# A graph-network kernel: one-hot duplicate matrices and target rows of edge tiles made one tile later, and another order of the first loads

**Profile.** One profiled execution on the slowest core, in us unless ns is written; L12 is line 12 of the kernel. 1 busy time (PEld: TensorE's weight loads), 2 busy tenths in 40 slices (PEclk: granted clock), 3 DMA queues, 4 the chain that ended last, 5 costly groups with the idle time before them and its releaser, 6 DMA issues.

```text
span 2418.9 us, 50665 instructions
## 1 busy us (share of the span) xinstructions
PE 2316.9 (96%) x13720; PEld 2029.9 (84%) x13720; DVE 1934.0 (80%) x5816; ACT 1151.4 (48%) x2664; POOL 1222.8 (51%) x999
## 2 busy tenths in 40 slices
PE   5999989999999979999999999989999999999996
PEld 4888777888888868888888888879999999999996
DVE  4777767777777767777777777769999999999997
ACT  3333333333333322222222222228888888888786
POOL 3224555444444323333333333336877777777787
PEclk9999999999999989999999999999999999999998
DMA  9996776677533333333333334336877777777784
GB/s 345 410 401 180 210 205 200 210 222 241 153 86 72 74 85 87 87 87 86 83 83 81 83 87 139 87 101 235 282 256 269 261 262 264 259 266 259 265 281 144
DMA packets 178172, 452.66 MB, mean 187 GB/s; under 512 B 23850, under 2 KB 82762, under 8 KB 178054
## 3 DMA queue, kind: packets, MB, share of 16 engines
q1 hardware_dynamic: 134470, 396.21, 47.1%
q0 software_dynamic: 40864, 52.68, 12.2%
q10 hardware_dynamic: 2720, 2.62, 0.3%
HBM read 259.02 MB, written 192.42 MB: 187 GB/s over the span
## 4 chain that ended last, share of the span: by engine, by line
PE 63%; DVE 22%; issue 10%; POOL 2%; DMA 2%; SPq 1%; DVEq 1%; ACT 0%; POOLq 0%; ACTq 0%
PE psM L620 54%; DVE cst L1146 6%; DVE dst_row L1124 5%; DVE psM L1115 4%; PE psT L594 3%; PE psT L569 3%; DVE dst_row L1131 2%; DVE psS L1157 2%; PE psS L583 1%; PE psS L581 1%; POOL agg L487 1%; DVE loA L883 1%; DVE loB L883 1%; DMA dst_row<-in_dst_dram 1%; DVE cnr L1137 1%
## 5 line engine op out<-in xcount | busy, mean ns | idle before, releaser
L986 DVE SCALAR_TENSOR_TENSOR xg<-psM,cw,xg 128x256 f32<-128x256 f32 x1568 | 684.6, 478 | 352.9 <-PE psM L620 352.5
L620 PE MATMUL psM<-basis_hi,hiA 128*128 128x512 f32 x1960 | 796.6, 406 | 25.5 <-DVE loA L883 25.5
L620 PE MATMUL psM<-basis_hi,loA 128*128 128x512 f32 x1960 | 778.9, 397 | 0.0
L620 PE MATMUL psM<-basis_lo,hiA 128*128 128x512 f32 x1960 | 775.7, 396 | 0.0
L487 POOL DMA_INDIRECT agg<-magg,sidx x156 | 248.3, 1592 | 717.8 <-ACT magg L767 477.9
L620 PEld LDWEIGHTS psM<-basis_hi,hiA 128*128 128x128 f32 x1960 | 370.5, 189 | 96.9 <-issue 25.2
L620 PEld LDWEIGHTS psM<-basis_hi,loA 128*128 128x128 f32 x1960 | 370.6, 189 | 89.1
L620 PEld LDWEIGHTS psM<-basis_lo,hiA 128*128 128x128 f32 x1960 | 372.7, 190 | 67.7
L736 ACT ACTIVATE xg<-psM,cw 128x256 f32<-128x256 f32 x392 | 164.7, 471 | 368.9 <-DVE xg L1096 225.3
L544 POOL TENSOR_TENSOR xg<-dst_row,xg 128x512 f32<-128x512 f32 x196 | 253.1, 1292 | 165.3 <-DVE dst_row L1131 165.1
L664 PE MATMUL psM<-hiA,loop_hi 128*128 128x256 f32 x784 | 240.9, 307 | 21.0 <-issue 21.0
(11 more groups left out here) (100 smaller groups left out, 4291.9 us busy)
## 6 DMA issues: line engine op xcount, KB each, us to landing
xg<-in_x_dram SPq DMA_DIRECT2D x196, 512.0 KB, 5.5
agg<-agg_init SPq DMA_DIRECT2D x194, 512.0 KB
basis_raw<-agg SPq DMA_DIRECT2D x98, 512.0 KB, 6.6
dst_row<-agg SPq DMA_DIRECT2D x98, 512.0 KB, 4.2
out_dram<-xg SPq DMA_DIRECT2D x97, 512.0 KB, 4.8
pre_e<-xg SPq DMA_DIRECT2D x98, 128.0 KB, 4.0
xg<-pre_e SPq DMA_DIRECT2D x98, 128.0 KB, 2.8
dst_row<-in_dst_dram SPq DMA_DIRECT2D x10, 625.0 KB, 12.1
```

The costliest lines, as they stand in the source:

```text
L620: last = pe.matmul(psM[b][:], h[:, k % 2, kh * P:(kh + 1) * P], w[:, kh, b * W2:(b + 1) * W2], start=(n == 0), stop=(n == 3 * KH - 1))
L986: dve.scalar_tensor_tensor(out=acc[:, s, j], in0=psM[b][:, j * D:(j + 1) * D], scalar=cw[:, s, n + 2:n + 3], in1=acc[:, s, j], op0=ALU.mul ...
```

**Timings so far.**

- time, median of 3 runs: 2420.01 us (2419.51 to 2420.33)
- the profiled execution: its time, its span: 2421.01 us, 2418.9 us
- TensorE matmul busy: 2316.9 us, 96% of the span
- VectorE busy: 1934.0 us, 80%
- ScalarE busy: 1151.4 us, 48%
- GpSimd busy: 1222.8 us, 51%
- chain of work that ended last: PE 63%, DVE 22%, issue 10%, POOL 2%, DMA 2%
- granted TensorE clock, mean: 0.985 of full speed

**Reference program.**

```python
h = jnp.maximum(_layernorm(x), 0.0)
enorm = exp(-0.1 * td / (td.max() + 1e-8))      # td = max(current_time - edge_weight, 0)

def _rgcn_layer(h, basis, comp, loop_w, bias, src, dst, etypes, enorm):
    hsrc = h[src]                               # 12500 x 256
    coef = comp[etypes]                         # 12500 x 10
    msg = sum(coef[:, b:b + 1] * (hsrc @ basis[b]) for b in range(10))
    msg = msg * enorm
    agg = segment_sum(msg, dst, num_segments=N)
    return agg + bias + h @ loop_w

h_init = h
h = relu(_rgcn_layer(h, basis1, comp1, loop_w1, bias1, ...))
h = relu(_rgcn_layer(h, basis2, comp2, loop_w2, bias2, ...))
return x + layernorm(h + h_init) * ln_g + ln_b
```

**Change tried.** Three things. In both edge stages `same_e`, `count_e`, `detour_e` and `index_e` of a tile are put into the next tile's turn of VectorE's list, at the same places there; the wait for the broadcast list `dst_row` goes from before tile 0 to just before the first `same_e`, in tile 1's turn. On GpSimd the iota of the spare rows' numbers goes from behind the first three coefficient gathers to the front, before the first row gathers. On the DMA queue the ten transfers of `dst_row` (625 KB each) are issued before the four of the bias, and the four of `g_bc` and `b_bc` (128 KB each) at tile 2 and no longer before the first two tiles of x.

```diff
@@ sync: the first loads @@
             load_weights(0, loop_w1)
             load_list(dst_i, dst, s_dst)
-            load_bias(0, bias1)
             for part in range(ROW_PARTS):
                 load_dst_row(part)
-            for j in range(2):
-                sp.dma_start(g_bc[:, j, :], flat(ln_g).to_broadcast([P, D])).then_inc(s_gb, 16)
-                sp.dma_start(b_bc[:, j, :], flat(ln_b).to_broadcast([P, D])).then_inc(s_gb, 16)
+            load_bias(0, bias1)
             for k in range(2):
                 load_stat_x(0, k)
...
                 if t == 2:
+                    for j in range(2):
+                        sp.dma_start(g_bc[:, j, :], flat(ln_g).to_broadcast([P, D])).then_inc(s_gb, 16)
+                        sp.dma_start(b_bc[:, j, :], flat(ln_b).to_broadcast([P, D])).then_inc(s_gb, 16)
                     sp.wait_ge(s_loop_lo, 1)
                     load_weights(1, loop_w2)
@@ gpsimd @@
+            pool.iota(spare[:], pattern=[[0, ET]], base=N, channel_multiplier=1,
+                      allow_small_or_imprecise_dtypes=True).then_inc(s_fill, 1)
             pool.wait_ge(s_src, 16 * 3)
             for t in range(3):
                 gather_rows(0, t)
...
             for t in range(3):
                 gather_coefs(t)
-            pool.iota(spare[:], pattern=[[0, ET]], base=N, channel_multiplier=1,
-                      allow_small_or_imprecise_dtypes=True).then_inc(s_fill, 1)
             pool.wait_ge(s_fill, 1)
@@ vector: before the edge tiles, and a tile's turn @@
                     weigh(0, 0, 0, 0)
-                    dve.wait_ge(s_dst_row, 16 * ROW_PARTS)
...
+                        if before:
+                            if l == 0 and isinstance(t, int) and t == 1:
+                                dve.wait_ge(s_dst_row, 16 * ROW_PARTS)
+                            same_e(t - 1, 1 - s)
                         if here:
-                            same_e(t, s)
                             combine(t, s, 1)
                         if before:
                             lo_messages(t - 1, 1 - s)
                         if next2:
                             measure_e(t + 2, (k + 2) % TE, it + (k + 2) // TE)
-                        if here and l == 0:
-                            count_e(t, s)
+                        if before and l == 0:
+                            count_e(t - 1, 1 - s)
                         if here:
                             combine(t, s, 2)
                         if next2:
                             aggregate_e(t + 2)
-                        if here and l == 0:
-                            detour_e(t)
+                        if before and l == 0:
+                            detour_e(t - 1)
                         if next1:
                             lo_e(t + 1, 1 - s)
-                        if here and l == 0:
-                            index_e(t)
+                        if before and l == 0:
+                            index_e(t - 1)
                         if here:
                             combine(t, s, 3)
```

**Predicted.** The prediction took TensorE to bound the edge stages almost without a gap, leaving only the start to change. From 2420.01 us, a summed saving of 5 us gave 2415.0 us, range 2410.8 to 2418.2.

**After the run.** New time over old: 1.0035, so close to no change.

The change made the kernel slower: 2426.36 us median of 9 runs (2421.92 to 2431.79), against 2417.37 us (2416.3 to 2420.33) for the kernel before on the same chip. The ratio is 1.0035, 95% interval 1.0024 to 1.0045; by the medians it is +9.0 us. In a later session the same kernel took 2421.12 us beside 2417.31, ratio 1.0010 (0.9999 to 1.0021): the sign held, though that interval just reaches 1, and the size did not. The 2420.01 us from which the forecast started was the median of three runs; of nine it is 2417.37.

A forecast was written before the change was run, and what follows sets the result against it.

The forecast's parts named there:

- TensorE runs almost without a gap in the edge stages, so the steady tiles should not change: Edge stages: VectorE has spare time in every tile, so moved comparisons leave steady tiles and round ends unchanged.
- What can change is the start: Tiles 0 and 1: without both VectorE waits tile 1 starts near 32 us, alone 8 us or about 9.5.
- The next stop: End of tile 0's turn: VectorE stops again for the statistics of x, with about 4 us of work after it.
- near 43: Tile 1's fifth bank on TensorE: predicted to start near 43 us instead of 48.46.
- about 38: Statistics of x in tile 0's turn: predicted time in us, instead of 41.14.
- the sum: Whole start: 5 us saved; 3.5 if x comes at 39.5 us, 8 if at 35.
- earlier by perhaps 2 to 4 us: Load of x: moving the 0.5 MB of g and b from before it brings it in that much earlier.
- The way to a slower kernel that I named: Iota before first row gathers: its 9.00 us delays tile 0's end to near 41, about 2421 us; slower by over 0.2%: 0.06.

**Why the prediction was wrong.**

The forecast was about 5 us less; measured were 9.0 us more, and 3.8 us more in a second session. The main cause of the measured outcome: the moved loads made the 98 fills of the first aggregate end later (the last was issued at 190.50 us instead of 187.14), and the first scatter waits for all of them. It was issued at 200.94 us instead of 195.15 (200.43 us in the second trace of the changed kernel). GpSimd issues gathers and scatters from one list, so the source rows of tiles 24 and on came later too, and until tile 42 it is GpSimd with two scatters a tile, not TensorE, that sets the pace. In the turn of tile 42 TensorE, 3.1 us ahead until tile 24, was 10.3 us behind: it had waited 9.2 us more than before and lost an estimated 4 us more at a lower granted clock (0.97 against 0.99 over 200 us). Adding four transfers of 512 KB to the fills of the kernel before, and nothing else, moved the first scatter to 202.20 us and the time from 2417.31 to 2421.40 us; undoing both changes to the order of the loads brought the changed kernel back to 2418.23 beside 2417.74 us, so the later comparisons and the earlier iota are not what made it slower.

- **"TensorE runs almost without a gap in the edge stages, so the steady tiles should not change": this is the step that failed.** TensorE waited 11.1 us for rows between 200 and 400 us in the kernel before already, 5.5% of a stretch that I took for bound by TensorE. The chain of the profile gave TensorE 63% of the whole span and hid a stretch of 18 tiles with another limit. What is gained ahead of such a stretch can be lost in it: with both load orders put back, TensorE was 2.2 us ahead at tile 2 and 0.6 us at tile 42; with the bias alone put back, 4.6 and 1.0 us. With g and b after all fills it was 3.7 and 3.5 us, so not every execution loses it; but no variant's median was faster than the kernel before beyond the noise.
- **"What can change is the start": it did, by 3.1 us at tile 2.** The waits for the iota and for the list fell away and the gap of 8.19 us closed. The next stop was, as predicted, the statistics of x at the end of tile 0's turn, and the fifth bank of tile 1 started at 43.78 us where I had said near 43. That near agreement is partly luck: x came 2 us later than the "about 38" of the sum, and 38 and the 4 us of work behind it make 42, not 43. The sum's own scale (3.5 us saved with x at 39.5) fits what was measured at tile 2, 3.1 us with x at 40.15.
- **x was to come in "earlier by perhaps 2 to 4 us": it was 1.0 us.** With both load orders put back, VectorE waited for x until 41.06 us; with g and b away from before x it was there at 40.15 and 39.63 us in the two traces of the changed kernel, at 39.01 us with the bias put back before the list, and at 39.03 us with g and b after all fills. So taking 0.5 MB from before x brought it in 0.9 to 2.1 us earlier, at or below the low end of the guess. The place of the bias does not explain the spread: it is issued ahead of x in all of these, and x came at 39.0 us with it in either place.
- **The way to a slower kernel that I named, the iota's 9 us ahead of the first gathers, did not happen.** At the front the iota took 0.25 us at 2.83 us and the first gather was issued at 6.01 us, as before (5.98). The wait belonged to its place behind the all-reduce. The all-reduce kept its own, 9.81 us against 9.2. The Trainium skill (GPSIMD Engine Reference, 2.1 Instruction dispatch) says that the first call to freshly loaded GpSimd code costs about 6 us with no instruction in the profile. The trace of before shows two silent waits, both longer: 9.20 us before the all-reduce, whose input was ready for the last 8.6 us of it, and 9.10 us before the iota behind it. That code loading is what they are, no run here shows.
- **Moving transfers was costed only at its two ends.** I asked what g and b ahead of x had cost, and not what they would cost in their new place, the midst of the fills. Both halves of the load change are needed for the loss: with the bias alone put back in the changed kernel the time was 2418.24 us, with g and b after all fills in it 2416.78 us, and with g and b at tile 2 in the kernel before 2417.50 us, each beside 2417.74. With both, the rate at 60 to 70 us fell to 254 and 270 GB/s in the two traces; with the bias in front it fell to 359 GB/s, and to 350 with g and b at tile 2 in the kernel before. Against the 414 GB/s at this place before, the same four transfers take away at least twice as much when the bias came late; why is not settled.

Also open is the size. The changed kernel was 9.0 us slower in one session and 3.8 us in another, with the first scatter equally late; in the second trace GpSimd went faster from there (gather of tile 42 at 377.74 against 384.28 us) and the granted clock from 200 to 400 us was 1.00 against 0.97. That execution was 0.4 us behind the one before at tile 42, so it does not show where the 3.8 us of its session's medians come from.

**What to carry to other kernels.**

A time saved at the start can be lost again at every later point that is set by something the start doesn't move. So look for the first wait on a fixed amount of traffic (here: all fills landed) and ask for the busy engine's waits behind it before counting a gain. Work that only fills spare bandwidth can be on the path as soon as a semaphore waits for the last of it. Traffic added to it can then delay that wait (four transfers of 512 KB: 7.0 us here), and so can an order of loads that the queues work off more slowly; an engine that issues gathers and scatters in one list passes the delay on to whoever needs the gathers.

**What the runs showed of the hardware.**

Loads that copy one row of 1 KB to 128 partitions (four of 128 KB) pulled the queues far down in some places: 0.5 MB of bias, with little beside it, took about 5 us before. The view of the DMA queues of the kernel before, from 13 to 18 us (slices of an eighth of a us, then packets by size):

```profile
GB/s 329 374 382 308 283 209 164 98 90 90 82 25 98 82 82 90 82 82 16 82 74 90 41 0 16 57 66 66 74 25 8 8 49 82 74 57 74 57 74 82
DMA packets 549, 0.52 MB, mean 103 GB/s; under 512 B 126, under 2 KB 529, under 8 KB 549
```

From 13.9 us on no slice is above 98 GB/s and the mean is 63, where the list of targets, copied in the same manner but in pieces of 5 KB, ran at about 400 GB/s (406 at 20 to 30 us, with other traffic). A like fall was seen after at 60 to 66 us with g and b (mean 145 GB/s). But g and b in their old place, between the list and x, hardly showed (398 GB/s at 30 to 40 us), so the size of a piece alone does not explain it.

A wait of TensorE can cost more than its length: after the gap of 3.54 us in tile 1 its 512-column matmuls took 0.63 us instead of 0.39 for about 3 us, and the mean granted clock from 40 to 50 us was 0.83: part of that window passed at the lower of its two levels (1.2 against 2.4 GHz). In the second trace of the same kernel the gap at this place was 2.10 us, no matmul behind it was slow, and the clock from 40 to 50 us was 1.00; that is part of why its lead at tile 2 was 4.8 us and not 3.1.
